# First attention of an eight-core transformer: q and k terms of two pairs and all outputs copied between SBUF tiles, values projected transposed

### What is the reference?

```python
# x: (4, 1024, 128), 16 heads of 8
Q = (x @ Wq.T + bq).reshape(Bb, Tt, H, hd).transpose(0, 2, 1, 3)
K = (x @ Wk.T + bk).reshape(Bb, Tt, H, hd).transpose(0, 2, 1, 3)
V = (x @ Wv.T + bv).reshape(Bb, Tt, H, hd).transpose(0, 2, 1, 3)
scores = jnp.einsum('bhqd,bhkd->bhqk', Q, K) / jnp.sqrt(jnp.float32(hd))
scores = scores + jax.nn.sigmoid(et_gate) * tp + is_gate     # tp: time_bias by distance, clipped
attn = jax.nn.softmax(scores, axis=-1)
context = jnp.matmul(attn, V)
context = context.transpose(0, 2, 1, 3, 4).reshape(Bb, Tt, D)
x = _layernorm(x + context @ Wo.T + bo)
```

### What was edited?

- `keep_first` copies the terms of pairs 0 and 1 from the tile `parts` straight into `q_pair` and `k_pair`, in twelve DMAs for each pair. Those of pair 0 are issued in `project` (nine by SyncE, three by ScalarE), those of pair 1 by SyncE at the start of `attend`.
- All terms are still stored to DRAM, by four DMAs in `attend`, behind those copies; SyncE waits for them ahead of the early loads. `load_pair` has four DMAs where it had six, and reads with broadcasts; `k_terms` has three rows where it had five.
- Values are projected with the weights as the stationary operand, as q and k are, get their bias on ScalarE and are turned by eight transposes; half of `v_all` is then written by ScalarE and half by VectorE, in four copies each.
- Each pair's output goes to the tile `slot`, which `project_out` transposes; only its last transpose waits for the stores. The DRAM tensor `mixed` and its reload are gone.

```diff
--- before.py
+++ after.py
@@ -354,11 +354,23 @@
 def load_pair(sp, g, pair):
 
     row = pair % BATCH * OWN + pair // BATCH * BIAS_DH
-    rows = 3 * BIAS_DH
+    sem, rows = g.s_qk[pair % 2], 3 * BIAS_DH
+    sp.dma_start(g.k_pair[:, pair % 2, :],
+                 g.k_terms[row:row + BIAS_DH].rearrange("d t s -> (d t) s").unsqueeze(0).to_broadcast([3, rows, SEQ])).then_inc(sem, 16)
     for n in range(3):
-        sp.dma_start(g.q_pair[n * rows:(n + 1) * rows, pair % 2, :], g.q_terms[row:row + BIAS_DH].rearrange("d t n -> (d t) n"))\
-          .then_inc(g.s_qk[pair % 2], 16)
-        sp.dma_start(g.k_pair[n * rows:(n + 1) * rows, pair % 2, :], g.k_terms[row:row + BIAS_DH, n:n + 3, :]).then_inc(g.s_qk[pair % 2], 16)
+        sp.dma_start(g.q_pair[n * rows:(n + 1) * rows, pair % 2, :],
+                     g.q_terms[row:row + BIAS_DH, n].unsqueeze(1).to_broadcast([BIAS_DH, 3, SEQ])).then_inc(sem, 16)
+
+
+def keep_first(eng, g, pair, u, which):
+
+    rows, cols, of = 3 * BIAS_DH, slice(u * CH, (u + 1) * CH), slice(pair * OWN, pair * OWN + BIAS_DH)
+    for n in range(3):
+        if which == 0:
+            eng.dma_start(g.q_pair[n * rows:(n + 1) * rows, pair, cols],
+                          g.parts[of, u, 0, n].unsqueeze(1).to_broadcast([BIAS_DH, 3, CH])).then_inc(g.s_qk[pair], 16)
+        else:
+            eng.dma_start(g.k_pair[n * rows:(n + 1) * rows, pair, cols], g.parts[of, u, 1]).then_inc(g.s_qk[pair], 16)
 
 
 def project(nc, g):
...
@@ -377,25 +388,25 @@
         raw_bias = ph.sb("raw_bias", [P, REACH])
         whole = ph.sb("whole", [P, 2, CH])
         rest = ph.sb("rest", [P, 2, CH])
-        parts = ph.sb("parts", [P, 2, 2, 3, CH], BF16)
+        parts = g.parts
+        vT = ph.sb("vT", [P, 2, CH])
         p_q = [ph.ps(f"q{i}", [P, CH]) for i in range(2)]
         p_v = [ph.ps(f"v{i}", [P, CH]) for i in range(2)]
-        s_in, s_first, s_m, s_w, s_r, s_v, s_vc, s_st = (
-            ph.sem(n) for n in ("in", "first", "m", "w", "r", "v", "vc", "st"))
+        p_t = [ph.ps(f"t{i}", [P, CH]) for i in range(2)]
+        s_vm, s_vw = ph.sem("vm"), ph.sem("vw")
+        s_in, s_first, s_m, s_w, s_r, s_v = (ph.sem(n) for n in ("in", "first", "m", "w", "r", "v"))
         s_p1, s_p2, s_p3 = ph.sem("p1"), ph.sem("p2"), ph.sem("p3")
         s_e, s_one, s_f, s_n, s_tab, s_bq = (ph.sem(n) for n in ("e", "one", "f", "n", "tab", "bq"))
         s_xT, s_own = ph.two("xT"), ph.sem("own")
-        INS = 4
-        STORES = 3
+        INS = 3
         with nc.Block() as block:
             @block.sync
             def _(sp):
 
                 sp.dma_start(w[:], g.dram["L0_attn_wT"][:, :, :]).then_inc(s_first, 16)
-                sp.dma_start(bias[:], g.dram["L0_attn_bqk"][:, :]).then_inc(s_first, 16)
+                sp.dma_start(bias[:], g.dram["L0_attn_bqkv"][:, :]).then_inc(s_first, 16)
                 for u in range(2):
                     sp.dma_start(xT[:, u], g.dram["L0_attn_xT"][:, u]).then_inc(s_xT[u], 16)
-                sp.dma_start(bv[:], g.dram["L0_attn_bv_row"][:, :]).then_inc(s_in, 16)
                 sp.dma_start(raw_bias[:], g.dram["L0_attn_bias"][:, :]).then_inc(s_in, 16)
                 for i, of in enumerate((g.dram["L0_attn_et_gate"], g.dram["L0_attn_is_gate"])):
                     sp.dma_start(gates[:, i:i + 1], of.rearrange("a b c -> (a b c)").partition_broadcast(P))\
...
@@ -405,13 +416,10 @@
                 for u in range(2):
                     sp.wait_ge(s_p3, u * 2 + 2)
                     cols = slice(u * CH, (u + 1) * CH)
-                    sp.dma_start(g.q_terms[:, :, cols], parts[:, u, 0]).then_inc(s_st, 16)
-                    sp.dma_start(g.k_terms[:, 0:3, cols], parts[:, u, 1]).then_inc(s_st, 16)
-                    sp.dma_start(g.k_terms[:, 3:5, cols], parts[:, u, 1, 0:2]).then_inc(s_st, 16)
-
-                sp.wait_ge(s_st, NCH * 16 * STORES)
-                load_pair(sp, g, 0)
-                load_pair(sp, g, 1)
+                    keep_first(sp, g, 0, u, 0)
+                    if u == 0:
+                        keep_first(sp, g, 0, u, 1)
+
                 sp.wait_ge(s_own, 32)
                 ph.clear_before(sp)
 
...
@@ -426,14 +434,15 @@
                         for i in range(BATCH):
                             mm = pe.matmul(p_q[n][i * OWN:(i + 1) * OWN, :], w[:, n, :], xT[:, u, i, :], start=True, stop=True)
                         mm.then_inc(s_m, 1)
-                pe.wait_ge(s_in, 16 * INS)
                 for u in range(2):
-                    pe.matmul(p_v[u][:], g.ones[0:1, :], bv[:], start=True, stop=False)
                     for i in range(BATCH):
-                        for j in range(MIXED_TILES):
-                            at = (i * MIXED_TILES + j) * OWN
-                            mm = pe.matmul(p_v[u][:, at:at + OWN], xT[:, u, i, j * P:(j + 1) * P], w[:, 2, :], start=False,
-                                           stop=(i == BATCH - 1 and j == MIXED_TILES - 1))
+                        mm = pe.matmul(p_v[u][i * OWN:(i + 1) * OWN, :], w[:, 2, :], xT[:, u, i, :], start=True, stop=True)
+                    mm.then_inc(s_vm, 1)
+                pe.wait_ge(s_own, 32)
+                for u in range(2):
+                    pe.wait_ge(s_vw, u + 1)
+                    for j in range(MIXED_TILES):
+                        mm = pe.transpose(p_t[u][:, j * P:(j + 1) * P], vT[:, u, j * P:(j + 1) * P], g.ident[:])
                     mm.then_inc(s_v, 1)
 
             @block.scalar
...
@@ -456,9 +465,15 @@
                 act.wait_ge(s_in, 16 * INS)
                 act.activation(grown[:], gates[:, 0:1], ACT.Exp, scale=-1.0).then_inc(s_e, 1)
                 for u in range(2):
-                    act.wait_ge(s_v, u + 1)
-                    act.activation(g.v_all[:, :, u * MIXED_TILES:(u + 1) * MIXED_TILES].rearrange("p i j h d -> p i (j h d)"),
-                                   p_v[u][:].rearrange("p (i n) -> p i n", i=BATCH), ACT.Copy).then_inc(s_vc, 1)
+                    if u == 1:
+                        act.wait_ge(s_p3, 4)
+                        keep_first(act, g, 0, 1, 1)
+                    act.wait_ge(s_vm, u + 1)
+                    act.activation(vT[:, u], p_v[u][:], ACT.Identity, bias=bias[:, 2:3], scale=1.0).then_inc(s_vw, 1)
+                act.wait_ge(s_v, 1)
+                for i in range(BATCH):
+                    act.activation(g.v_all[:, i, 0:MIXED_TILES].rearrange("p j h d -> p j (h d)"),
+                                   p_t[0][:].rearrange("p (j i n) -> p j i n", j=MIXED_TILES, i=BATCH)[:, :, i], ACT.Copy)
 
             @block.vector
             def _(dve):
...
@@ -485,6 +500,10 @@
                 dve.wait_ge(s_tab, 1)
                 dve.wait_ge(s_n, 1)
                 dve.tensor_scalar(g.time_bias[:], raw_bias[:], shift[:], None, ALU.add)
+                dve.wait_ge(s_v, 2)
+                for i in range(BATCH):
+                    dve.tensor_copy(g.v_all[:, i, MIXED_TILES:TB].rearrange("p j h d -> p j (h d)"),
+                                    p_t[1][:].rearrange("p (j i n) -> p j i n", j=MIXED_TILES, i=BATCH)[:, :, i])
 
 
 def attend(nc, g):
...
@@ -494,7 +513,7 @@
     GROUPS = TB // MIXED_TILES
     HALF = KT // 2
     with Phase(nc, "att") as ph:
-        q, k, s_qk, QK = g.q_pair, g.k_pair, g.s_qk, 6 * 16
+        q, k, s_qk, FIRST, LATER = g.q_pair, g.k_pair, g.s_qk, 12 * 16, 4 * 16
         v = ph.sb("v", [P, KT, VP])
         gather = ph.sb("gather", [P, VP])
         biased = ph.sb("biased", [P, 2, SEQ])
...
@@ -526,8 +545,8 @@
             @block.sync
             def _(sp):
                 def store(pair):
-                    sp.dma_start(g.mixed[bass.ds(pair, 1), :, :].rearrange("a (p t) d -> p (a t d)", t=TB),
-                                 out[:].rearrange("p n t d -> p (n t d)")).then_inc(s_st, 16)
+                    half = pair % 2 * (P // 2)
+                    sp.dma_start(g.slot[half:half + P // 2, pair // 2, :], out[:].rearrange("p n t d -> p (n t d)")).then_inc(s_st, 16)
 
                 def body(before):
 
...
@@ -537,8 +556,16 @@
                     store(before)
                     load_pair(sp, g, before + 3)
 
+                for u in range(2):
+                    for which in range(2):
+                        keep_first(sp, g, 1, u, which)
+                for u in range(2):
+                    cols = slice(u * CH, (u + 1) * CH)
+                    sp.dma_start(g.q_terms[:, :, cols], g.parts[:, u, 0]).then_inc(g.s_terms, 16)
+                    sp.dma_start(g.k_terms[:, :, cols], g.parts[:, u, 1]).then_inc(g.s_terms, 16)
+                sp.wait_ge(g.s_terms, 64)
                 for sem in s_qk:
-                    sp.wait_ge(sem, QK)
+                    sp.wait_ge(sem, FIRST)
                 g.early.issue(sp)
                 sp.wait_ge(s_s, TB)
                 load_pair(sp, g, 2)
...
@@ -548,14 +575,13 @@
                     sp.wait_ge(s_st, pair * 16)
                     sp.wait_ge(s_out, pair * GROUPS + GROUPS)
```

(45 more changed lines are left out.)

### What does the profiler show before the change?

The page is one execution under the profiler, slowest core; times in us unless marked ns, Lnnn a source line. Parts: engine busy times, 40 slices in busy tenths (PEclk is TensorE's granted clock), DMA queues, the critical chain, the costliest instruction groups (busy, mean ns, idle before and its releaser), DMA issues. The chain is left out here.

```text
span 1415.3 us, 39130 instructions; the slowest of 8 cores (1389.8 to 1415.3 us)
## 1 busy us (share of the span) xinstructions
PE 1186.7 (84%) x15647; PEld 820.0 (58%) x15647; DVE 973.3 (69%) x2047; ACT 783.0 (55%) x1297; POOL 502.5 (36%) x420
## 2 busy tenths in 40 slices
PE   5999999994849998788575779989888899898984
PEld 3566666663526775566343456666666666566663
DVE  2788888884357425666344778888888778778862
ACT  2788888883313433355322456666756666566662
POOL 0000000002100003100104877777777767776740
PEclk7899999997768999799676899999999999999996
DMA  5400000001300000000200224333333333333220
GB/s 165 114 19 20 20 20 19 20 12 33 103 3 1 1 0 1 1 3 3 87 17 1 56 70 101 78 87 97 88 95 81 91 79 88 84 86 78 65 66 14
DMA packets 70805, 73.17 MB, mean 52 GB/s; under 512 B 25867, under 2 KB 44577, under 8 KB 70370
## 3 DMA queue, kind: packets, MB, share of 16 engines
q1 hardware_dynamic: 70626, 70.68, 19.4%
HBM read 34.39 MB, written 2.95 MB: 26 GB/s over the span
## 5 line engine op out<-in xcount | busy, mean ns | idle before, releaser
L3092 POOL TENSOR_TENSOR loc_rot<-loc_rot,loc_part 128x512 f32<-128x512 f32 x120 | 153.7, 1282 | 140.7 <-DVE loc_part L2805 140.7
L2623 PE MATMUL loc_p_w<-local_wqkv,loc_sT 128*128 128x512 f32 x360 | 195.6, 628 | 3.7 <-DVE loc_part L2805 2.2
L634 DVE CUSTOM_DVE_ANT_0 att_biased<-att_p_s,time_bias 128x1024 f32<-128x1024 f32 x128 | 156.3, 1222 | 43.5 <-ACT att_probs L684 28.3
L3100 POOL TENSOR_TENSOR loc_rnorm<-loc_floor,minus_half 128x16 f32<-128x16 f32 x60 | 173.6, 2906 | 0.2
L684 ACT ACTIVATE att_probs<-att_biased,att_least 128x1024 f32<-128x1024 f32 x128 | 147.5, 1152 | 46.6 <-DVE att_least L634 42.6
L575 PE MATMUL att_p_t<-ident,att_probs 128*128 128x128 f32 x1024 | 142.6, 277 | 6.8 <-DVE att_pT L642 5.4
L2803 DVE TENSOR_TENSOR loc_rot<-loc_p_w,local_table 128x512 f32<-128x512 f32 x120 | 82.6, 689 | 92.0 <-ACT loc_square L2964 78.4
L575 PEld LDWEIGHTS att_p_t<-ident,att_probs 128*128 128x128 f32 x1024 | 118.3, 142 | 43.2 <-issue 15.8
L2964 ACT ACTIVATE loc_square<-loc_p_w 128x512 f32<-128x512 f32 x120 | 69.3, 606 | 93.9 <-PE loc_p_w L2623 93.9
L721 POOL COPY att_v<-v_all 128x64 f32<-128x64 f32 x16 | 3.8, 238 | 272.0 <-PE att_p_o L587 272.0
L642 DVE COPY att_pT<-att_p_t 128x512 f32<-128x512 f32 x128 | 87.8, 686 | 3.0 <-PE att_p_t L575 3.0
(11 more groups left out here) (426 smaller groups left out, 2548.2 us busy)
## 6 DMA issues: line engine op xcount, KB each, us to landing
loc_vw<-loc_v SPq DMA_DIRECT2D x478, 64.0 KB, 2.0
local_wqkv<-in_L_ffn_Wqkv SPq DMA_DIRECT2D x36, 256.0 KB, 3.9
local_wo<-in_L_ffn_Wo SPq DMA_DIRECT2D x6, 512.0 KB, 4.2
q_pair<-q_terms SPq DMA_DIRECT2D x48, 48.0 KB
k_pair<-k_terms SPq DMA_DIRECT2D x48, 48.0 KB
local_w<-in_L_ffn_W1p SPq DMA_DIRECT2D x6, 384.0 KB, 3.3
prj_xT<-in_L_attn_xT SPq DMA_DIRECT2D x2, 1024.0 KB, 9.4
expert_w<-in_L_ffn_w SPq DMA_DIRECT2D x1, 2048.0 KB, 10.7
```

What stands on the lines that cost most here:

```text
L634: dve.tensor_tensor_reduce(biased[:, t % 2, :], p_s[t % 2][:], g.time_bias[:, TB - 1 - t:TB - 1 - t + SEQ], 1.0, -NEG, ALU.add, ALU.min, l ...
L2623: pe.matmul(p_w[n % 2][:], sT[:, step % 2, 0:P], ly.wqkv[:, side(step), m * CH:(m + 1) * CH], start=True, stop=True)\
L3092: pool.tensor_tensor(rot[:, m], rot[:, m], part[:, m], ALU.add).then_inc(s_add, 1)
L3100: pool.tensor_tensor(rnorm[:, half], floor_[:, half], g.minus_half[:, 0:LOCAL_HEADS], ALU.pow).then_inc(s_pow, 1)
```

### What were the times without the change?

| what | us |
|---|---|
| time of the profiled execution | 1417.1 |
| span of its slowest core (of eight: 1389.8 to 1415.3) | 1415.3 |
| busy PE / DVE / ACT / POOL | 1186.7 / 973.3 / 783.0 / 502.5 |
| DVE, bias and minimum, 128x1024, 128 times | 1.222 each |
| ACT, exponential, 128x1024, 128 times | 1.152 each |
| SyncE, issue of one q_pair load / one k_pair load | 0.46 / 0.65 |
| window 0 to 37 us: PE busy, mean granted clock, DMA share | 19.9, 0.78, 0.55 |
| window 180 to 324 us: PE busy, mean granted clock, DMA share | 140.0, 1.00, 0.06 |

### What did the forecast say?

Up to about 37 us the kernel was taken as bound by a chain of split, store to DRAM and read-back before the attention's TensorE work. Sum: 1409 - 9.3 + 4.5 - 4.4 = about 1400 us, range 1394 to 1406.

### Faster or slower?

Change in run time: +0.89%.

The change made the kernel slower: 1423.07 us (median of four runs, 1419.27 to 1425.61) against 1408.53 us (four runs, 1407.57 to 1413.51), a ratio of 1.0089, with a 95% interval of 1.0064 to 1.0114. The table divides the profiled executions by stage; each number is the median over the eight cores, read from the starts of the first and last instructions of a stage. The last 13 us, behind the local transformer, are the same in both and left out.

A forecast was written before the change was run, and what follows sets the result against it.

The forecast's parts named there:

- later stages only shift: Stages behind the first attention: predicted to move in time without changing length, so no term in the sum.
- The strongest way to the other side: First attention: slow direct copies make pairs 1 and 2 late by over 14 us together, about 1412 us; no separate chance.
- The front: Start to first attention scores: store, landing and pair 1 loads leave the chain; scores near 27.7 us, 9.3 us earlier.
- The price of pair 2: First attention: pair 2's loads land near 64 us, wanted at 59.6, so TensorE stalls some 4.5 us.
- The end: Last attention output to its transposes: one copy between SBUF tiles leaves about 1.9 of 6.3 us, gain 4.4 us.
- the two gains: Earlier first scores, 9.3 us, and the shorter way from last attention output to its transposes, 4.4 us.

### Why was the prediction wrong: the later stages did not merely shift?

The prediction was 1400 us with a range of 1394 to 1406, and it gave a kernel slower by over 0.5% a chance of 0.05. The kernel took 1423.07 us, slower than before by 0.89%.

**The step that failed.** The prediction said that "later stages only shift". The main cause of the measured outcome is in one of them, the multilevel attention. The change has 44 matmuls and 44 weight loads fewer in the value projection, which puts all later TensorE code 88 places earlier in the blocks of about 256 instructions (16,384 bytes) in which it is fetched. In the multilevel attention TensorE then comes to the end of a block 202 to 236 instructions into a run of 256 instructions that it gets through in 1.77 us, and the next block is not there yet: on core 0 seven holes of 1.5 to 2.1 us, and from 600 to 675 us a mean granted clock of 0.91 in place of 1.00. In each of the 49 holes of the eight cores a packet of the instruction queue had ended 1.2 to 1.6 us before TensorE went on. The stage took 150.1 us in place of 133.4. With 88 filler instructions added to the changed kernel it took 134.0 us and the kernel was level with before (ratio 1.0009, 0.9989 to 1.0029). With 168 filler instructions added to the kernel before, and nothing else, which is 88 places back in blocks of 256, the stage took 149.8 us and the kernel 0.82% longer (0.37 to 1.27). The strongest way to the other side that was named, direct copies that make pair 1 and pair 2 late by over 14 us together, was not this: TensorE waited for pair 2 alone, 8.5 us.

**The front.** It was predicted that the first scores would come at 27.7 us, 9.3 earlier. They came at 27.0 us, 8.2 earlier than the median of before, 35.2 us; the 9.3 were counted from the slowest core. This step held.

**The price of pair 2.** A stall of 4.5 us was predicted, because the direct copies and stores push back 41 loads of weights and constants for later stages, and pair 2's loads behind them in the same queue. The mechanism held and its size was off: the stall was 8.5 us in the median (6.8 to 11.4). On core 0 the twelve copies of pair 1 took 8.6 us to issue and not 6.6, pair 2 was issued from 62.97 us on (60.5 in the prediction), and its last load landed near 68.8 (64). The time at which TensorE wants pair 2 rests on a misread row. The scores at 68.84 us of core 6 of the kernel before, taken for pair 2's first, are those of pair 1's last tile, as each pair has 16 score matmuls and these are the 31st and 32nd; in the changed kernel the wait for pair 2 stands ahead of the 33rd on every core. Pair 2's first came at 71.30 us on that core:

```profile
71.30 0.65 PE L566 MATMUL att_p_s<-k_pair,q_pair 72*128 72x512 bf16 x2
```

That is 34.3 us after the first scores and not 31.8. With the right row the prediction's own sum gives a stall of about 2 us, so that its 4.5 came nearer by luck. The sum also had no term for the clock: after the stall TensorE ran at half its clock, to about 82 us on core 0. Together the first attention took 11.2 us longer, which alone ate the 8.2 us of the front. With pair 2's load put ahead of the 41 others, the attention took 291.9 us from its first scores to its end, against 292.6 before and 303.8 with the change.

**The end.** 4.4 us of gain were predicted and 3.8 came: 2.6 us from the last instruction of the attention to the first transpose, where it was 6.4.

**What the sum was worth.** Without the shift of the code, the terms that were foreseen gave a kernel that is level with before, not 0.6% faster. Most of the difference is the first attention's 11.2 us in place of 4.5, and the rest the two gains, 12.0 us in place of 13.7. With both costs taken away the ratio was 0.9937 (0.9898 to 0.9975). Three of the prediction's small sums are off and change nothing here: 27.7 and 31.8 make 59.5, 41 and 19.9 make 60.9, and 14 us on top of 1400 make 1414. About clocks, the Trainium skill, "TensorE: Matmul & The Clock Gate", section "Part 1: The HAM clock gate (the "warmup" mystery)", has it that the throttled state is the default and that activity releases it; the trace agrees, with 0.50 behind the stall and 1.00 again once TensorE had worked on.

### What carries over to other kernels?

A change that alters the number of TensorE instructions moves all code behind it, so compare the stages that it does not touch before explaining the ones that it does. A gap "issue" in the middle of a run of short matmuls with nothing to wait for is a sign of it, and a few filler instructions in an idle stretch test it within one run. The filler has to be short itself and to end before the inputs land. When a critical load is moved earlier, ask also what the next load in the same queue stands behind: here 41 loads, the first of which was not needed for another 270 us.

### What did the runs show of the hardware?

- A run of 128 matmuls and 128 weight loads takes 1.77 us, about 7 ns an instruction. The end of a block near its end costs a hole of 1.5 to 2.1 us (core 0); the hole comes where the count modulo 256 of the compiled program stands at 234 to 235. Where that place falls in the middle of the run (places 60 to 121 at its start) or close behind its first instruction (228), no hole is seen.
- With the holes of the changed kernel and of the kernel before with 168 filler instructions taken together, a packet of the instruction queue ended 1.2 to 1.6 us before TensorE went on in all 101. On core 0 of the changed kernel that packet begins 0.9 to 1.4 us after the run does and takes 0.9 to 1.4 us. So a block that is used up faster than the next one comes is what costs. Why the packet does not begin earlier is open.
- Short holes of this kind are part of the local transformer in both kernels: on core 0, gaps over 1 us without a releaser sum to 9.8 us before and 9.2 us after in that stage. On all cores there are 70 before and 68 after, each 1.2 to 1.6 us behind the end of a packet. Whether another place of the code would remove them was not tried.
- 88 increments of a semaphore by TensorE's sequencer stand 0.15 us apart in the trace, 13.3 us in all. They delayed the first scores by 6.8 us, as TensorE's inputs are there at 8.9 to 9.7 us. 22 small float32 matmuls, the same 88 instructions, delayed nothing (27.0 us).
- Why the hole is missing on single tiles and cores where its neighbours have it is open.
